# Three starting counts set at the top of VectorE's program, and prologue work moved from VectorE to DMA and ScalarE, in a graph-attention kernel

## The edit

- Three semaphores (`low_read`, `banks_read`, `hid_ok`) get their starting counts at the top of VectorE's program instead of behind head 0's cuts.
- The two byte copies of the untouched adjacency into S8 go from VectorE to DMAs on SyncE's queue.
- The score rows go to DRAM and head 0's row comes back on ScalarE's DMA queue, without SyncE's loads of the adjacency waiting for them.
- ScalarE compares 9 tiles of head 0 instead of 6, VectorE 7 instead of 10; five of ScalarE's lie between and right behind the `near` steps.
- `less_max` comes before VectorE's first S additions, whose order against the comparisons changes, as do TensorE's turns against its projections; the first cut comes before the fourth fill.
- Head 0's cuts have a semaphore of their own, `first_masked`; SyncE's loop over heads is unrolled. GpSimd's last two parts have 3 and 1 blocks, not 2 and 2.

```diff
--- before.py
+++ after.py
@@ -16,7 +16,7 @@
 IW = CH // IPB
 NACT = 11
 NDVE = NB - NACT
-NACT0 = 6
+NACT0 = 9
 NDVE0 = NB - NACT0
 LOW = 2.0 ** 11
 VLOW = 2.0 ** 7
@@ -37,13 +37,12 @@
 ONE8 = 8.0
 ADJ1 = 2.0 ** -6
 S_SCALE = 2.0 ** -5
-QCUTS = [0, 4, 8, 12, 14, NB]
+QCUTS = [0, 4, 8, 12, 15, NB]
 Q = len(QCUTS) - 1
 EARLY = KB - 1
 FIRST = 6
 SEQ_BANK = [0, 1, 3, 4, 5, 6] + [b % 2 for b in range(FIRST, NB)]
 SUM_BANK, S_BANK, AB_BANK = 2, 3, 7
-ROWS_OUT = 7
 RQ = 4
 XCUTS = [0, 1, 2, 4, 8, 12, NB]
 
@@ -180,6 +179,7 @@
         act_masked = sem("act_masked")
         dve_cmp = sem("dve_cmp")
         masked = sem("masked")
+        first_masked = sem("first_masked")
         built = sem("built")
         weighted_ok = sem("weighted_ok")
         high_ok = sem("high_ok")
@@ -263,30 +263,24 @@
                 if b >= NST:
                     sp.wait_ge(near_ok, b - NST + 1)
                 sp.dma_start(stage[:, b % NST, :], near_v[b]).then_inc(adj_in[b % NST], 16)
-                if b == ROWS_OUT:
-                    sp.wait_ge(abrow_ok, 1)
-                    for c in range(4):
-                        sp.dma_start(a_dram[:, c * CH:(c + 1) * CH], abrow[2 * H * c:2 * H * c + H, :])\
-                          .then_inc(arow_out, 16)
-                    sp.wait_ge(arow_out, 64)
-                    for q in range(RQ):
-                        at = slice(q * (N // RQ), (q + 1) * (N // RQ))
-                        sp.dma_start(rows[:, 0, at], a_dram[0:1, at].broadcast_to((P, N // RQ))).then_inc(rows_in[0], 16)
+            sp.dma_start(S8[:, 0:KEPT, 3 * CH:], adjT[:, 0:KEPT, 3 * CH:]).then_inc(kept_ok, 16)
+            sp.wait_ge(near_ok, NB)
+            sp.dma_start(S8[:, KEPT:, :], adjT[:, KEPT:, :]).then_inc(kept_ok, 16)
             sp.wait_ge(seq_mm, NB)
             for q in range(RQ):
                 at = slice(q * (N // RQ), (q + 1) * (N // RQ))
                 sp.dma_start(rows[:, 1, at], a_dram[1:2, at].broadcast_to((P, N // RQ))).then_inc(rows_in[1], 16)
-            with sp.Fori(0, (H - 2) // 2) as hp:
-                for k in range(2):
-                    h = hp * 2 + k
-
-                    sp.wait_ge(masked, hp * (2 * NB) + NB * (k + 1))
-                    for q in range(RQ):
-                        at = slice(q * (N // RQ), (q + 1) * (N // RQ))
-                        if q:
-                            sp.wait_ge(rows_in[k], hp * (16 * RQ) + 16 * (RQ + q))
-                        sp.dma_start(rows[:, k, at], a_dram[bass.ds(h + 2, 1), at].broadcast_to((P, N // RQ)))\
-                          .then_inc(rows_in[k], 16)
+            for h in range(H - 2):
+                if h == 0:
+                    sp.wait_ge(first_masked, NG)
+                else:
+                    sp.wait_ge(masked, NB * h)
+                for q in range(RQ):
+                    at = slice(q * (N // RQ), (q + 1) * (N // RQ))
+                    if q:
+                        sp.wait_ge(rows_in[h % 2], 16 * (RQ * (h // 2 + 1) + q))
+                    sp.dma_start(rows[:, h % 2, at], a_dram[h + 2:h + 3, at].broadcast_to((P, N // RQ)))\
+                      .then_inc(rows_in[h % 2], 16)
             sp.wait_ge(group_done, NG * H)
             sp.dma_start(WO, w_out.rearrange("(k p) n -> p k n", p=P)).then_inc(wo_in, 16)
             sp.dma_start(bias, b_out.rearrange("(o d) -> o d", o=1).broadcast_to((P, D))).then_inc(bias_in, 16)
@@ -400,8 +394,15 @@
                 near(b)
             act.wait_ge(abrow_mm, 4)
             act.activation(abrow, pb[AB_BANK][:, :], ACT.Copy).then_inc(abrow_ok, 1)
+            act.wait_ge(abrow_ok, 1)
+            for c in range(4):
+                act.dma_start(a_dram[:, c * CH:(c + 1) * CH], abrow[2 * H * c:2 * H * c + H, :]).then_inc(arow_out, 16)
             for b in range(FIRST):
                 seq_out(b)
+            act.wait_ge(arow_out, 64)
+            for q in range(RQ):
+                at = slice(q * (N // RQ), (q + 1) * (N // RQ))
+                act.dma_start(rows[:, 0, at], a_dram[0:1, at].broadcast_to((P, N // RQ))).then_inc(rows_in[0], 16)
             near(3)
             near(4)
             seq_out(6)
@@ -412,28 +413,32 @@
             act.activation(vv[:, 0, :, :], bcol[:, :, :], ACT.Exp).then_inc(e_ok, 1)
             act.activation(vv[:, 1, :, :], bcol[:, :, :], ACT.Exp, scale=ALPHA).then_inc(e_ok, 1)
             act.activation(up[:, :, :], Wt[:, :, 0, 0:H], ACT.Exp, scale=ALPHA - 1.0).then_inc(e_ok, 1)
+            near(7)
             seq_out(8)
-            near(7)
             near(8)
+            act.wait_ge(rows_in[0], 16 * RQ)
+            compare(1, 0, 0)
             seq_out(9)
             near(9)
+            near(10)
             seq_out(10)
-            near(10)
+            compare(1, 1, 0)
+            near(11)
             seq_out(11)
-            near(11)
             near(12)
+            compare(1, 2, 0)
+            near(13)
             seq_out(12)
-            near(13)
+            near(14)
             seq_out(13)
-            near(14)
             near(15)
             seq_out(14)
-            act.wait_ge(rows_in[0], 16 * RQ)
-            compare(1, 0, 0)
+            compare(1, 3, 0)
+            compare(1, 4, 0)
             seq_out(15)
             act.wait_ge(sums_mm, 4)
             act.activation(sums16, pb[SUM_BANK][:, :], ACT.Copy).then_inc(sums_ok, 1)
-            for t in range(1, NACT0):
+            for t in range(5, NACT0):
                 compare(1, t, 0)
             act.wait_ge(near_ok, NB)
 
@@ -509,6 +514,9 @@
 
         @block.vector
         def _(dve):
+            dve.sem_inc(low_read, 1)
+            dve.sem_inc(banks_read, 2)
+            dve.sem_inc(hid_ok, 1)
             for k in range(KB):
                 dve.wait_ge(w_in[k], 16)
             dve.wait_ge(a12_in, 32)
@@ -597,40 +605,33 @@
                 at = slice(c * CH, (c + 1) * CH)
                 m = masks[:, 1, :, at].bitcast(u32)
                 dve.wait_ge(near_full, c + 1)
-                dve.tensor_tensor(m, m, adjT[:, :, at].bitcast(u32), ALU.bitwise_and).then_inc(masked, 1)
+                dve.tensor_tensor(m, m, adjT[:, :, at].bitcast(u32), ALU.bitwise_and).then_inc(first_masked, 1)
 
             maximum()
             top_of()
+            less_max()
             s_outs(0, 4)
-            less_max()
             dve.wait_ge(e_ok, 3)
             for kind, sign in ((0, 1.0), (1, -1.0)):
                 dve.tensor_scalar(vv[:, kind, :, :], vv[:, kind, :, :], sign * VSCALE * VLOW, None,
                                   ALU.mult).then_inc(scal_ok, 1)
             dve.wait_ge(rows_in[0], 16 * RQ)
-            whole_rows(0, 4)
-            s_outs(4, 8)
-            whole_rows(4, 6)
-            s_outs(8, 16)
-            whole_rows(6, NDVE0)
-            s_outs(16, 24)
-            dve.wait_ge(near_ok, KEPT)
-            late = adjT[:, 0:KEPT, 3 * CH:].bitcast(u32)
-            dve.tensor_tensor(S8[:, 0:KEPT, 3 * CH:].bitcast(u32), late, late, ALU.bitwise_and).then_inc(kept_ok, 1)
-            s_outs(24, NU)
-            dve.wait_ge(near_ok, NB)
-            late = adjT[:, KEPT:, :].bitcast(u32)
-            dve.tensor_tensor(S8[:, KEPT:, :].bitcast(u32), late, late, ALU.bitwise_and).then_inc(kept_ok, 1)
+            whole_rows(0, 3)
+            s_outs(4, 16)
+            whole_rows(3, 5)
+            s_outs(16, NU)
+            whole_rows(5, NDVE0)
             dve.wait_ge(s_ok, NU)
-            dve.wait_ge(kept_ok, 2)
+            dve.wait_ge(kept_ok, 32)
             for c in range(NG):
                 empties(c)
                 filled(c)
-            dve.wait_ge(act_masked, NACT0)
-            dve.wait_ge(dve_cmp, NDVE0)
-            for c in range(NG):
+                if c == 2:
+                    dve.wait_ge(act_masked, NACT0)
+                    dve.wait_ge(dve_cmp, NDVE0)
+                    first_cut(0)
+            for c in range(1, NG):
                 first_cut(c)
-            dve.sem_inc(masked, NB - NG)
             dve.wait_ge(deg_mm, 1)
             row_sums = pb[AB_BANK][:, 0:NB].rearrange("p (m c) -> p c m", m=4)
             dve.tensor_tensor(deg[:, :].rearrange("p (c m) -> p c m", c=4), row_sums,
@@ -639,9 +640,6 @@
                               ALU.is_gt, ALU.mult).then_inc(prep, 1)
             dve.wait_ge(deg_sum, 1)
             dve.tensor_scalar(deg[:, :], deg[:, :], 0.5 / ADJ1, 1.0, ALU.mult, ALU.add).then_inc(deg_r, 1)
-            dve.sem_inc(low_read, 1)
-            dve.sem_inc(banks_read, 2)
-            dve.sem_inc(hid_ok, 1)
 
             def s_pair(r, k):
 
@@ -955,22 +953,24 @@
             turns(0, 4)
             project(8, 0, KB)
             project(9, 0, KB)
-            add_rows(4, 7)
+            add_rows(4, 8)
+            turns(4, 8)
             project(10, 0, KB)
-            add_rows(7, 8)
-            turns(4, 8)
+            turns(8, 16)
             project(11, 0, KB)
-            turns(8, 16)
             project(12, 0, KB)
-            add_rows(8, 11)
```

(24 more changed lines are left out.)

## What the kernel has to compute

```python
def gat(x, adj, W_seq, a1, a2, W_out, b_out):
    seq = (x @ W_seq).reshape(N, H, DH)
    score1 = jnp.einsum('nhd,d->hn', seq, a1)
    score2 = jnp.einsum('nhd,d->hn', seq, a2)
    scores = jax.nn.leaky_relu(score1[:, :, None] + score2[:, None, :], negative_slope=0.2)
    scores = scores + (1.0 - adj)[None, :, :] * -65500.0
    attn = jax.nn.softmax(scores, axis=-1)
    hidden = jnp.einsum('hij,jhd->ihd', attn, seq).reshape(N, D_IN)
    return jax.nn.elu(hidden @ W_out + b_out)

def second(x, A):                      # Coefficient2 = adj, A = adj
    s = (A + A.T) * 0.5 + eye(N)
    dinv = jnp.sum(s, axis=1) ** -0.5
    return (adj @ (dinv[:, None] * s * dinv[None, :])) @ x

x = layernorm(x + gat(x, adj, ...))
x = layernorm(x + second(x, adj))
```

## Baseline

| what | before |
|---|---|
| median of 3 runs | 803.03 us |
| the profiled execution's own time | 804.7 us |
| its span | 802.9 us |
| PE (TensorE matmul) busy | 761.3 us, 95% |
| DVE (VectorE) busy | 560.3 us, 70% |
| ACT (ScalarE) busy | 443.8 us, 55% |
| POOL (GpSimd) busy | 83.8 us, 10% |
| chain that ended last | PE 85%, DVE 11%, issue 1%, DMA 1%, ACT 1% |
| ScalarE's comparison, 128x2048, L386 | x171, mean 1990 ns |
| VectorE's comparison, 128x2048, L566 | x85, mean 1289 ns |

### Profiler output for the unedited kernel

How to read it: one execution, slowest core, us unless ns; L and a number is a source line. 1 busy time by engine, 2 the same in 40 slices (tenths; PEclk the granted TensorE clock), 3 DMA queues, 4 the chain that set the end, 5 groups by cost and what they waited for, 6 DMA issues and landing times.

```text
span 802.9 us, 30349 instructions
## 1 busy us (share of the span) xinstructions
PE 761.3 (95%) x14102; PEld 559.4 (70%) x14102; DVE 560.3 (70%) x813; ACT 443.8 (55%) x358; POOL 83.8 (10%) x142
## 2 busy tenths in 40 slices
PE   7999539999999999999999999999989999999997
PEld 2344239999999999999999999544434444444443
DVE  3169897999999999999999982499942222153343
ACT  0676591988889988889888880255421111100000
POOL 3049410000000000000000000133300000011111
PEclk9999759999999999999999999999999999999999
DMA  7875101011111111111111001122100000011101
GB/s 289 344 312 214 54 26 57 30 56 57 42 32 43 56 57 43 44 43 44 56 56 43 17 5 69 41 65 65 42 0 1 1 0 1 1 53 39 40 32 47
DMA packets 20058, 50.57 MB, mean 63 GB/s; under 512 B 2336, under 2 KB 2336, under 8 KB 17888
## 3 DMA queue, kind: packets, MB, share of 16 engines
q1 hardware_dynamic: 19936, 48.67, 17.0%
HBM read 44.34 MB, written 4.33 MB: 61 GB/s over the span
## 4 chain that ended last, share of the span: by engine, by line
PE 85%; DVE 11%; issue 1%; DMA 1%; ACT 1%; SPq 0%; POOL 0%; POOLq 0%; DVEq 0%
PE pb L1095 26%; PE pb L1030 16%; PE pb L1047 16%; PE pb L1045 16%; PE pb L894 6%; PE pb L1065 2%; DVE S L562 2%; DVE seq L820 1%; DVE stats L795 1%; DVE rows L807 1%; DVE rows L791 1%; DVE rows L805 1%; DMA seq<-in_x_turned 1%; DVE adjT L592 1%; PE pb L912 1%
## 5 line engine op out<-in xcount | busy, mean ns | idle before, releaser
L386 ACT ACTIVATE big<-rows,negb 128x2048 int8<-128x2048 f32 x171 | 325.3, 1990 | 0.0
L1047 PE MATMUL pb<-vals,big 128*128 128x66 f16 x4096 | 256.4, 193 | 0.0
L1045 PE MATMUL pb<-vals,big 128*128 128x66 f16 x4096 | 256.3, 192 | 0.0
L1045 PEld LDWEIGHTS pb<-vals,big 128*128 128x128 fp8e4 x4096 | 253.8, 97 | 0.0
L1047 PEld LDWEIGHTS pb<-vals,big 128*128 128x128 fp8e5 x4096 | 253.5, 96 | 0.0
L571 DVE TENSOR_TENSOR big<-big,adjT 128x512 uint32<-128x512 uint32 x240 | 151.8, 685 | 0.8 <-ACT big L386 0.8
L1030 PE MATMUL pb<-vals,adjT 128*128 128x66 f16 x4096 | 133.9, 196 | 0.1
L1030 PEld LDWEIGHTS pb<-vals,adjT 128*128 128x128 fp8e4 x4096 | 131.9, 99 | 0.5 <-issue 0.4
L1095 PE MATMUL pb<-big,S 128*128 128x512 f16 x512 | 112.5, 383 | 2.7 <-ACT big L479 2.7
L1095 PE MATMUL pb<-big,adjT 128*128 128x512 f16 x512 | 110.7, 379 | 0.0
L566 DVE TENSOR_SCALAR big<-rows,negb 128x2048 uint8<-128x2048 f32 x85 | 109.0, 1289 | 2.0 <-DMA rows<-a_rows 2.0
(11 more groups left out here) (113 smaller groups left out, 563.4 us busy)
## 6 DMA issues: line engine op xcount, KB each, us to landing
big<-in_adj_turned SPq DMA_DIRECT2D x16, 1024.0 KB, 8.6
rows<-a_rows SPq DMA_DIRECT2D x64, 256.0 KB, 3.2
vals<-in_x SPq DMA_DIRECT2D x16, 256.0 KB, 2.5
out<-vals SPq DMA_DIRECT2D x16, 256.0 KB, 2.0
seq<-in_x_turned SPq DMA_DIRECT2D x3, 1024.0 KB, 12.6
rows<-in_L_gnn_W_seq SPq DMA_DIRECT2D x4, 256.0 KB, 4.4
big<-in_L_gnn_W_out SPq DMA_DIRECT2D x1, 1024.0 KB, 5.1
seq<-in_x_turned SPq DMA_DIRECT2D x2, 256.0 KB, 5.4
```

Source lines behind the costliest of these rows:

```text
L386: act.activation(masks[:, slot, t, :].bitcast(i8), rows[:, 1 - slot, :], ACT.Sign, bias=negb[:, t, bass.ds(h, 1)], scale=-1.0).then_inc(ac ...
L1045: pe.matmul(bank[:, i * IW:i * IW + VC], mask.bitcast(fp8), vals[:, k, jb, 0:VC], start=False, stop=False, skip_group_check=True)
L1047: last = pe.matmul(bank[:, i * IW:i * IW + VC], mask.bitcast(fp8w), vals[:, k, jb, VC:GC], start=False, stop=(jb == NB - 1), skip_group_ch ...
```

## Expected

The prediction took TensorE to bound the kernel. It added 14.4 us from the early counts and 2.6 us from the shorter prologue to 17 us, so 803.0 - 17 = 786 us, range 782.5 to 790.5 us.

## Timing with the edit

Change in run time: -1.5%.

The kernel takes 791.87 us after the change (median of 4 runs, 790.68 to 792.25) against 803.10 us before (4 runs). The ratio is 0.9849, with a 95% interval of 0.9832 to 0.9865: 1.5% faster, 11.2 us by the medians. The two profiled executions (804.7 and 792.02 us) lie 12.7 us apart, and so do their spans (802.9 and 790.2 us); the one before was 1.6 us above its kernel's median, so the traces show a little more gain than the medians. The forecast was 786 us, 782.5 to 790.5: the direction is right, the gain too large.

A forecast was written before the change was run, and what follows sets the result against it.

The forecast's parts named there:

- The main cause of the gain: Head 0's start on TensorE: with the starting counts set early, the adjacency part starts at 99.9 instead of 114.31, giving 14.4 us.
- so of the 4 us I count 2.6: Prologue: fills about 4 us earlier, but GpSimd's chain limits head 0's start and the early cut costs the fourth fill 2.2 us.
- the 97.3 that the sum assumes: Forecast start time in us of head 0 on TensorE, which started at 114.31 before the change.
- The prologue's 4 us: Ahead of the fills: VectorE loses three comparisons (1.29 us each) and the copies, so the fills come about 4 us earlier.
- Head 1, ScalarE and the rest of the path: Head 1's cuts end near 130, needed about 131; ScalarE's four comparisons (7.6 us) precede the first cut; the shift reaches the end.

## Review

### Why the prediction was wrong in size and right in direction

The kernel got 11.2 us faster (803.1 to 791.9; ratio 0.9849, 0.9832 to 0.9865), and the forecast was 17.

- **The main cause of the gain, right.** TensorE's head 0 waited for semaphore increments that stood behind all of VectorE's set-up and guarded nothing that head 0 needs. The forecast gave their move to the top 14.4 us. With that move alone the kernel went from 803.85 to 788.43 us (ratio 0.9814, 0.9790 to 0.9838), and with all the rest of the change but that move to 800.04. Inside the trace of the move alone head 0 starts 14.2 us ahead of the point where VectorE's set-up ends.
- **The step that failed: "so of the 4 us I count 2.6".** It took the 4 us by which the last projection comes sooner to pass on to head 0's values, less what GpSimd's small operations and the cut placed ahead of the fourth fill take. But the values came later, not sooner: from the start of ScalarE's copy-out of the last projection to the last value it took 101.1 - 87.2 = 13.9 us after the change and 99.95 - 91.17 = 8.8 us before. Of the 5.1 us between them 2.3 are GpSimd's later start behind the copy-out (2.9 us instead of 0.65) and the rest its longer chain (11.0 us instead of 8.1). Head 0 started at 101.3 us instead of the 97.3 that the sum assumes, so the term was mis-sized by 4.0 us: it measured -1.3 us, not +2.6. The forecast named GpSimd's chain as the limit and put nothing for VectorE's operations beside it.
- **What stood in its place.** GpSimd's operations stand still while VectorE runs one with both inputs in SBUF. GpSimd makes the values in parts of several row blocks each. With the last part cut to one block, its nine dependent operations began 2.9 us behind the copy-out, as the part of three blocks before it was still under way (two of that part's operations were caught by VectorE's comparisons: 1.21 and 1.32 us instead of 0.35 and 0.49), and so lay almost wholly under the fills and the first cut: four of them took 2.23, 2.08, 2.20 and 2.08 us, 8.6 in all, instead of 0.24 to 0.30 each. Two changes of one thing each show it: with VectorE's fills held until the values were done, the same nine operations took 0.24 to 0.39 us, the values were ready 7.7 us sooner, and the kernel took 789.08 us, less in spite of one wait more (the ratios' intervals overlap; the trace is what shows it); with GpSimd's last parts cut 2 and 2 again it took 787.67 us (ratio 0.9802, 0.9780 to 0.9824, clear of the change's). The new cut of GpSimd's parts thus cost about 4 us of what was forecast.
- **The trace of before had shown it.** Two of GpSimd's last operations there took 2.31 and 2.30 us beside two fills, and equal ones 0.39 and 0.30. The forecast rests on the time at which GpSimd ended and not on its rows. From the kernel before:

```profile
92.45 0.39 POOL L329 TENSOR_SCALAR vals<-Wt 128x66 f16<-128x66 f32 x1
...
93.39 0.30 POOL L333 TENSOR_TENSOR vals<-Wt 128x66 f16<-128x66 f32 x1
...
94.15 2.31 POOL L329 TENSOR_SCALAR vals<-Wt 128x66 f16<-128x66 f32 x1
...
97.01 2.30 POOL L333 TENSOR_TENSOR vals<-Wt 128x66 f16<-128x66 f32 x1
```

```profile
93.92 2.29 DVE L592 TENSOR_TENSOR adjT<-adjT,vals 128x2048 uint32<-128x2048 uint32 x1
...
96.85 2.29 DVE L592 TENSOR_TENSOR adjT<-adjT,vals 128x2048 uint32<-128x2048 uint32 x1
```

- **The prologue's 4 us, right in the trace and uncertain as a share.** The fills began at 89.45 instead of 93.20 us. But an unchanged prologue had them at 90.27 in another execution, so part of the 3.75 us may be variation of single executions. The whole rest of the change, without the early counts, is worth 3.8 us (800.04 against 803.85, ratio 0.9938 to 0.9970).
- **Head 1, ScalarE and the rest of the path, right.** Head 1's masks were ready at 129.7 us (forecast 130) and wanted at 135.9 (forecast 131; head 0 itself came later than forecast); the last comparison of head 0 on ScalarE ended near 96.4, ahead of the first cut at 98.24; and the 12.6 us won at head 0's mask part are the 12.7 us of the spans.

The sum, from the traces: 17 - 4.0 for the late values - 0.5 gives 12.5 us against 12.7 of the spans. The 0.5 is TensorE's second group of head 0, which took 2.99 us at a granted clock of 0.63 instead of 2.52 at 0.77; the first took 3.65 us at 0.50 in both. The medians differ by 11.2 us only: the profiled execution before took 804.7 us, 1.6 above its kernel's median. Both 11.2 and 12.7 lie within the ratio's interval (10.8 to 13.5 us).

### What to carry to other kernels

Before you credit a shorter path to a consumer, follow every semaphore that it waits for to its producer and read that engine's rows, not only their end: an operation whose equals take a tenth of its time is probably being held by another engine. A chain of small dependent GpSimd operations that lies beside long VectorE operations with two SBUF inputs is priced by how many of them meet one, not by its columns; place it ahead of them, in parts that don't queue up, or hold the VectorE operations for it. And look first for increments that only set a starting count and stand behind unrelated work: moving three of them was worth 15.4 us here (803.85 to 788.43), by the medians more than the whole change that includes them (11.2).

### What the runs showed of the hardware that I had not expected

- A GpSimd operation of 0.24 us took 2.23 us beside a 2.29 us VectorE bitwise operation on two SBUF inputs, and VectorE's was no longer for it (2.29 us with and without). VectorE's fp32 comparison (one SBUF input, 1.3 us) holds GpSimd as well: 1.21 us instead of 0.35. Its additions from PSUM (0.6 us each) don't: beside them GpSimd's operations took 0.35 to 0.49 us. The Trainium skill, page "SBUF — State Buffer", section "Who interferes with whom", names `tensor_scalar`, which this comparison is, among those that can contend in a 2-port mode when their operands meet its conditions; the 1.21 us agree.
- After 11.2 us of idleness TensorE's first 64 matmuls of head 0 took 3.65 us at a granted clock of 0.50 (1.2 GHz), where 64 at 1.00 (2.4 GHz) take 2.01. With the fills held, the third group ran at 1.00, and after an idle time of only 2.9 us the fourth took 3.5 us at 0.53: 1.5 us more than at full clock, on top of the wait.
